# Transposing the split second norm by DMA in a gated cross-attention and expert kernel

## The diff under test

For tiles 0 to 12 ScalarE writes the high float16 part of the normed rows, VectorE their difference from the scaled rows, and ScalarE adds the bias to get the low part; four DMAs on the SyncE queue transpose the two parts, 128 x 128 at a time, into `y2T`. TensorE's transposes and the two copies out of PSUM are left for tiles 13 to 15. Logits and ranks are one tile further back in TensorE's order, the loads of experts 2 to 7 are set between the transposing DMAs, VectorE chooses after the residual rather than before it, and TensorE waits for the copies of the rest rows ahead of tile 2 rather than in it.

```diff
+    TURNED = NT - 3
...
+        y2_hl = late[:, 0:2 * D].bitcast(F16).rearrange("p (b s d) -> p b s d", b=2, s=2)
+        y2_rest = late[:, 2 * D:4 * D].rearrange("p (b d) -> p b d", b=2)
...
-            for e in range(WS, NE):
-                sp.wait_ge(wT_lo_done, KD * (e - WS + 1))
-                load_expert(e)
+            for i in range(TURNED):
+                sp.wait_ge(y2_ready, i + 1)
+                if i >= 2:
+                    sp.wait_ge(logits_ready, i - 1)
+                for part in range(2):
+                    for k in range(KD):
+                        sp.dma_start(y2T[:, i % 2, part, k, :], y2_hl[:, i % 2, part, k * P:(k + 1) * P],
+                                     transpose=True).then_inc(y2T_loaded[i % 2], 16)
+                e = (i + 3) // 2
+                if i % 2 and e < NE:
+                    sp.wait_ge(wT_lo_done, KD * (e - WS + 1))
+                    load_expert(e)
...
+            def norm2_high(i, b):
+
+                row = root2(i, b)
+                if not below(i, 2):
+                    act.wait_ge(y2T_loaded[b], 64 * (i // 2))
+                nc.scalar.activation(y2_hl[:, b, 0, :], row[:, 0:D], ACT.Identity, bias=row[:, R_NMR:R_NMR + 1],
+                                     scale=row[:, R_RS:R_RS + 1]).then_inc(y2_hi_done, 1)
+
+            def norm2_low(i, b):
+                row = xr[:, bass.ds(i, 1), :].rearrange("p a d -> p (a d)")
+                act.wait_ge(y2_rest_done, i + 1)
+                if not below(i, 2):
+                    act.wait_ge(y2T_loaded[b], 64 * (i // 2))
+                nc.scalar.activation(y2_hl[:, b, 1, :], y2_rest[:, b, :], ACT.Identity,
+                                     bias=row[:, R_NMR:R_NMR + 1]).then_inc(y2_ready, 1)
...
+            def weight_step(s, m, h):
+                norm2_high(s, m % 2)
+                weight_high(s, m // KD, m % KD, h + 1)
+                norm2_low(s, m % 2)
...
+            def y2_low(i, b):
+                row = xr[:, bass.ds(i, 1), :].rearrange("p a d -> p (a d)")
+                dve.wait_ge(y2_hi_done, i + 1)
+                if not below(i, 2):
+                    dve.wait_ge(y2_ready, i - 1)
+                nc.vector.scalar_tensor_tensor(out=y2_rest[:, b, :], in0=row[:, 0:D], scalar=row[:, R_RS:R_RS + 1],
+                                               in1=y2_hl[:, b, 0, :], op0=ALU.mult, op1=ALU.subtract).then_inc(y2_rest_done, 1)
...
             def step(s, u):
-                choose(s - 2)
-                y2T_low(s - 1, 1 - u)
                 residual(s, u)
                 residual_scale(s, u)
+                choose(s - 2)
+                y2_low(s, u)
...
-            def logits(i, b):
-                pe.wait_ge(y2T_lo_done, i + 1)
+            def logits(i, b, uses):
+                if isinstance(i, int) and i >= TURNED:
+                    pe.wait_ge(y2T_lo_done, i - TURNED + 1)
+                else:
+                    pe.wait_ge(y2T_loaded[b], 64 * uses)
...
-            def step(s, u):
+            def step(s, u, uses):
                 attend(s, u, range(4))
-                ranks(s - 3)
-                logits(s - 2, u)
-                attend(s, u, range(4, 10))
-                y2_transposes(s - 1, 1 - u)
-                attend(s, u, range(10, NS))
-
-            attend(2, 0, range(7))
-            y2_transposes(0, 0)
+                ranks(s - 4)
+                logits(s - 3, 1 - u, uses)
+                attend(s, u, range(4, NS))
+
+            pe.wait_ge(p_lo_ready, NS)
             pe.wait_ge(rest_ready, 80)
-            attend(2, 0, range(7, NS))
-            logits(0, 0)
-            y2_transposes(1, 1)
-            attend(3, 1, range(9))
-            logits(1, 1)
-            attend(3, 1, range(9, 11))
-            ranks(0)
-            y2_transposes(2, 0)
+            attend(2, 0, range(NS))
+            attend(3, 1, range(11))
+            logits(0, 0, 1)
             attend(3, 1, range(11, NS))
             attend(4, 0, range(6))
-            ranks(1)
-            logits(2, 0)
-            attend(4, 0, range(6, 11))
-            y2_transposes(3, 1)
-            attend(4, 0, range(11, NS))
+            ranks(0)
+            logits(1, 1, 1)
+            attend(4, 0, range(6, NS))
```

More of the change, by code:

```diff
@@ L258, in bass_flamingo_gated_block @@
             "c_ready x1_done b6_done b2_done bsd_ready brs_done bnmr_ready")
-        y2_ready, y2T_ready, y2T_hi_done, y2T_lo_done = sems("y2_ready y2T_ready y2T_hi_done y2T_lo_done")
+        y2_ready, y2_hi_done, y2_rest_done, y2T_ready, y2T_hi_done, y2T_lo_done = sems(
+            "y2_ready y2_hi_done y2_rest_done y2T_ready y2T_hi_done y2T_lo_done")
+        y2T_loaded = [sem(f"y2T_loaded{b}") for b in range(2)]
         logits_ready, lg_done, lmax_done, wsel_done, wmax_done, onehot_ready, signed_ready, seen_ready = sems(
@@ L573, in y2T_out, with root2 @@
             def y2T_out(i, b):
-                act.wait_ge(y2T_ready, i + 1)
-                if not below(i, 2):
-                    act.wait_ge(logits_ready, i - 1)
+                n = i - TURNED
+                act.wait_ge(y2T_ready, n + 1)
+                act.wait_ge(logits_ready, i - 1)
                 nc.scalar.activation(y2T[:, b, 0, :, :], ps[:, T_BANKS[0], 0:D].rearrange("p (k t) -> p k t", k=KD),
                                      ACT.Copy).then_inc(y2T_hi_done, 1)
-            def norm2(i, b):
+            def root2(i, b):
                 act.wait_ge(b2_done, i + 1)
@@ L583, in norm2 @@
                 act.wait_ge(bnmr_ready, i + 1)
-                if not below(i, 2):
-                    act.wait_ge(y2T_ready, i - 1)
-                row = xr[:, bass.ds(i, 1), :].rearrange("p a d -> p (a d)")
+                return xr[:, bass.ds(i, 1), :].rearrange("p a d -> p (a d)")
+            def norm2(i, b):
+                row = root2(i, b)
+                if i < TURNED + 2:
+                    act.wait_ge(y2T_loaded[b], 64 * (i // 2))
+                else:
+                    act.wait_ge(y2T_ready, i - 1 - TURNED)
                 nc.scalar.activation(y2[:, b, :], row[:, 0:D], ACT.Identity, bias=row[:, R_NMR:R_NMR + 1],
                                      scale=row[:, R_RS:R_RS + 1]).then_inc(y2_ready, 1)
+            def norm2_high(i, b):
+                row = root2(i, b)
+                if not below(i, 2):
[6 more added lines that the diff above has]
+                if not below(i, 2):
+                    act.wait_ge(y2T_loaded[b], 64 * (i // 2))
+                nc.scalar.activation(y2_hl[:, b, 1, :], y2_rest[:, b, :], ACT.Identity,
+                                     bias=row[:, R_NMR:R_NMR + 1]).then_inc(y2_ready, 1)
             def slot_norm(n):
@@ L609, in step @@
             def step(s, u):
[L610 to L615, removed]
+                norm2_high(s, u)
+                norm2_low(s, u)
+            step(0, 0)
+            step(1, 1)
             weight_high(0, 0, 0, 1)
@@ L621, in _ @@
             weight_high(3, 1, 1, 1)
[L622 to L625, removed]
+            def weight_step(s, m, h):
+                norm2_high(s, m % 2)
+                weight_high(s, m // KD, m % KD, h + 1)
+                norm2_low(s, m % 2)
+            for s in range(4, TURNED):
+                weight_step(s, s % 4, s // 4)
+            for s in range(TURNED, NT):
+                if s > TURNED:
+                    y2T_out(s - 1, (s - 1) % 2)
+                norm2(s, s % 2)
+                weight_high(s, s % 4 // KD, s % KD, s // 4 + 1)
             act.wait_ge(gscale_ready, 3)
@@ L856, in residual_scale @@
                                                in1=row[:, R_RS:R_RS + 1], op0=ALU.mult, op1=ALU.mult).then_inc(bnmr_ready, 1)
+            def y2_low(i, b):
[5 more added lines that the diff above has]
+                                               in1=y2_hl[:, b, 0, :], op0=ALU.mult, op1=ALU.subtract).then_inc(y2_rest_done, 1)
             def y2T_low(i, b):
-                dve.wait_ge(y2T_hi_done, i + 1)
+                dve.wait_ge(y2T_hi_done, i - TURNED + 1)
                 nc.vector.tensor_tensor(y2T[:, b, 1, :, :], ps[:, T_BANKS[0], 0:D].rearrange("p (k t) -> p k t", k=KD),
@@ L985, in _ @@
             residual(1, 1)
+            y2_low(0, 0)
             residual_scale(1, 1)
-            y2T_low(0, 0)
+            y2_low(1, 1)
             dve.wait_ge(consts_ready, 11 + NE + GROUP + 1)
             dve.wait_ge(w_ready, KH + 3)
[L990 to L993, removed]
+            step(2, 0)
             step(3, 1)
@@ L997, in _ @@
             folded_bias()
-            with dve.Fori(3, NT // 2) as h:
+            with dve.Fori(3, TURNED // 2) as h:
                 step(2 * h, 0)
                 step(2 * h + 1, 1)
+            for s in range(TURNED // 2 * 2, TURNED):
+                step(s, s % 2)
+            residual(TURNED, TURNED % 2)
+            residual_scale(TURNED, TURNED % 2)
+            choose(TURNED - 2)
+            y2T_low(TURNED, TURNED % 2)
+            residual(NT - 2, 0)
```

(46 more changed lines are left out.)

## What the kernel has to compute

```python
def xattn(enc, dec):                     # context, normalised tokens
    a_t = softmax(einsum('bed,btd->bet', enc, dec), axis=-1)   # over tokens
    return einsum('bet,bed->btd', a_t, enc)

def ffn(x, gate_w, gate_b, expert_w, expert_b, out_w, out_b):
    idx = argmax(x @ gate_w + gate_b, axis=-1)
    all_out = einsum('td,edh->teh', x, expert_w) + expert_b
    sel = all_out of expert idx
    return sel @ out_w + out_b

x = x + tanh(g_xattn[0]) * xattn(ctx_1024, layernorm(x))
x = x + tanh(g_ffn[0]) * ffn(layernorm(x), ...)
```

## Where the time went without the edit

| | |
|---|---|
| time, median of 3 runs | 217.44 us (217.43 to 217.51) |
| profiled execution | 217.24 us, span 215.5 us |
| granted TensorE clock | 0.994 |
| busy: TensorE, VectorE, ScalarE, GpSimd | 92%, 75%, 52%, 71% of the span |
| share of the chain that ended last: TensorE, VectorE | 64%, 15% |
| stage of token tiles 2 to 15 | about 96 to 162 us of the span |

### Profiler output for the unedited kernel

How to read it: one execution, slowest core, us unless ns; L and a number is a source line. 1 busy time by engine, 2 the same in 40 slices (tenths; PEclk the granted TensorE clock), 3 DMA queues, 4 the chain that set the end, 5 groups by cost and what they waited for, 6 DMA issues and landing times.

```text
span 215.5 us, 5128 instructions
## 1 busy us (share of the span) xinstructions
PE 198.8 (92%) x1526; PEld 140.6 (65%) x1526; DVE 161.9 (75%) x514; ACT 113.0 (52%) x173; POOL 153.1 (71%) x200
## 2 busy tenths in 40 slices
PE   1989899999999999989999999999999999999960
PEld 1846344444444445868888888988999888687620
DVE  1796778898999989975977867766676894787650
ACT  2267795877778777836234354333445334654400
POOL 2469958979999766792968768888878810077773
PEclk9999999999999999999999999999999999999997
DMA  5999999993000230010024132330413214466421
GB/s 162 370 309 345 330 285 291 306 305 104 0 0 0 86 108 0 3 62 2 14 86 127 35 114 61 114 122 25 122 41 94 90 51 102 110 210 177 131 91 49
DMA packets 24700, 27.11 MB, mean 126 GB/s; under 512 B 2644, under 2 KB 23080, under 8 KB 24682
## 3 DMA queue, kind: packets, MB, share of 16 engines
q1 hardware_dynamic: 22730, 22.40, 35.3%
q0 software_dynamic: 1680, 4.22, 5.5%
q10 hardware_dynamic: 272, 0.26, 0.4%
HBM read 12.65 MB, written 13.76 MB: 123 GB/s over the span
## 4 chain that ended last, share of the span: by engine, by line
PE 64%; DVE 15%; POOL 7%; ACT 5%; issue 4%; DMA 2%; POOLq 1%; DVEq 0%; SPq 0%; ACTq 0%
PE ps L1153 21%; PE ps L1052 17%; PE ps L1129 10%; PE ps L1288 6%; DVE smax L728 2%; DMA xr<-in_x_dram 2%; PE ps L1266 2%; ACT prob L544 2%; PE ps L1067 2%; POOL p_lo L401 2%; PE ps L1163 2%; PE ps L1279 2%; PE ps L1039 1%; POOL cT_hi L397 1%; POOL ow_lo L441 1%
## 5 line engine op out<-in xcount | busy, mean ns | idle before, releaser
L1153 PE MATMUL ps<-cT_hi,p_hi 128*128 128x256 f16 x208 | 56.2, 273 | 0.8 <-DVE p_lo L770 0.8
L1153 PE MATMUL ps<-cT_hi,p_lo 128*128 128x256 f16 x194 | 52.9, 273 | 0.0
L1153 PE MATMUL ps<-cT_lo,p_hi 128*128 128x256 f16 x194 | 52.8, 272 | 0.0
L544 ACT ACTIVATE prob<-ps,nbias 128x2048 f32<-128x2048 f32 (+1 forms) x13 | 25.6, 1967 | 15.7 <-DVE nbias L731 12.8
L476 POOL TENSOR_SCALAR stage<-stage 128x512 f32<-128x512 f32 x16 | 23.9, 1494 | 13.9 <-ACT p_hi L564 7.9
L497 POOL DMA_INDIRECT out_dram<-p_lo x19 | 18.7, 986 | 19.9 <-DVE p_lo L971 14.4
L728 DVE TENSOR_REDUCE smax<-ps 128x2048 f32 (+2 forms) x12 | 27.5, 2291 | 5.3 <-PE ps L1052 3.8
L547 ACT ACTIVATE p_hi<-prob 128x2048 f32 (+2 forms) x13 | 24.8, 1911 | 1.3
L1052 PE MATMUL ps<-yT_hi,cT_hi 128*128 128x512 f16 (+1 forms) x88 | 22.7, 380 | 1.0 <-ACT prob L544 1.0
L1153 PEld LDWEIGHTS ps<-cT_hi,p_hi 128*128 128x128 f16 (+1 forms) x208 | 20.2, 97 | 3.7 <-DVE p_lo L770 1.1
L1052 PE MATMUL ps<-yT_hi,cT_lo 128*128 128x512 f16 (+1 forms) x88 | 22.6, 379 | 0.0
(11 more groups left out here) (184 smaller groups left out, 468.3 us busy)
## 6 DMA issues: line engine op xcount, KB each, us to landing
sorted_rows<-empty SPq DMA_DIRECT2D x4, 2201.5 KB, 21.5
stage<-in_L_ffn_expert_w_t_dram SPq DMA_DIRECT2D x8, 512.0 KB, 4.1
p_lo<-sorted_rows SPq DMA_DIRECT2D x19, 129.5 KB, 2.2
xr<-in_x_dram SPq DMA_DIRECT2D x3, 512.0 KB, 6.5
ctx<-in_ctx_dram SPq DMA_DIRECT2D x1, 1536.0 KB
stage<-in_ctx_t_dram SPq DMA_DIRECT2D x1, 768.0 KB, 8.7
stage<-in_ctx_t_dram SPq DMA_DIRECT2D x1, 577.0 KB, 9.4
xr<-in_x_dram SPq DMA_DIRECT2D x2, 256.0 KB, 4.1
```

The costliest lines, as they stand in the source:

```text
L544: nc.scalar.activation(prob[0:r, b, :], ps[0:r, 4 * b:4 * b + 4, :].rearrange("p a c -> p (a c)"), ACT.Exp, bias=nbias[0:r, bass.ds(j, 1)] ...
L1153: ins = nc.tensor.matmul(ps[:, C_BANKS[b], 0:D], left[0:right.shape[0], j, bass.ds(i * P, P)], right, start=j == 0 and m == 0, stop=j == N ...
```

## Forecast, written ahead of the run

The prediction took TensorE alone as the bound between about 124 and 162 us, with the transposing DMAs hidden. Its sum was 217.4 - 2.9 - 1.2 + 0.3 = 213.6 us, range 211.8 to 218.5 us.

## On the chip

Run time went up by 8.5%.

The changed kernel takes 235.97 us (median of 4 runs, 235.16 to 237.94) against 217.47 us in the same comparison: ratio 1.085, 95% interval 1.079 to 1.090. The profiled execution has a span of 234.0 us, 18.5 us more than before, and a mean granted clock of 0.972 in place of 0.994.

A forecast was written before the change was run, and what follows sets the result against it.

The forecast's parts named there:

- the condition: Four transposing DMAs per token tile on the SyncE queue take under 4.36 us together, so their latency should be hidden.
- The 9 us: Transposed rows are wanted some 9 us after they are ready, two tiles later, so the transposing DMAs' latency should be hidden.
- The prediction's strongest rival: SyncE queue works transposes singly, 1.25 us or more each: 5.0 us a tile, 5.5 us added, 223 us; slower overall 0.21.
- The 2.9 us of TensorE's transposes: Taking the second norm's transposes of 13 tiles off TensorE, 0.22 us each, saves 2.9 us.
- the 4.36 us forecast: Time of a steady token tile after the change, in place of 4.58 us, in which ScalarE, VectorE and GpSimd fit.
- The 1.2 us expected back in tiles 3 to 7: About half of 2.3 us too much there returns, with logits one tile later and no mid-tile wait for the norm.
- 0.3 was put: Cost in us of waiting for the rest rows, now ahead of all of tile 2.

## Afterwards

### Why the prediction was wrong

The forecast was 213.6 us, with a range of 211.8 to 218.5 us; measured were 236.0 us, against 217.5 before. The cause of the loss is the time that the SyncE queue spends on each transposing DMA: 1.23 us by the median, 1.32 us with the gaps and a few long ones, and no more for four times the bytes. Four for each token tile and half an expert load make 5.6 us a tile, where TensorE needs 4.4; the queue was busy with them from 99.7 to 173.9 us almost without a pause. The kernel took 236.0 us; with the same 128 KB of a tile transposed by one DMA in place of four it took 217.5 us, and that one held the queue 1.19 us. With the four as plain copies of the same bytes, 0.60 us each and no transposition, so that the gate read other values, it took 219.0 us. With only the two high parts transposed, and the low parts left out of the logits, it took 219.0 us as well. What the queue does in the 1.23 us no run shows.

**The price of the new operation was left open, and the wrong side of it was taken for likely.** The prediction said that no row shows a transposing DMA, that the result is wanted some 9 us later, and that the latency should be hidden if the four take under 4.36 us together. It then put nothing for them into its sum and gave a faster kernel 0.73. No row bore out the condition. The 9 us argue about latency: the last transpose landed 2.3 us after its issue, which alone would have been hidden. What counts in a steady loop is how long each instruction holds its queue, four times a tile. That term was not in the sum; it is 5.3 us a tile, and 5.6 with the loads.

**The way to a slower kernel was named with its mechanism and given too small a price.** The prediction's strongest rival said that the queue works the transposes one after another at 1.25 us or more, and gave 223 us. The median is 1.23 us; but the price counted neither the loads of experts on the same queue (0.68 us each, every second tile) nor the gaps and long instructions, and set 5.0 us a tile against the 4.58 of before, where the queue's floor is 5.6. The kernel had 5.7 us a tile where the one with a single DMA has 4.36: 13 x (5.7 - 4.36) = 17.4 us. That is what the traces show: the last of the 52 is issued 73 us after the first and lands 2.33 us later, and the logits of tile 12 come at 175.05 us. With one DMA for each tile they come at 157.38 us:

```profile
157.38 0.17 PE L1237 MATMUL ps<-gw_hi,ctx 128*128 128x8 f16 x1
```

These 17.7 us are nearly all of the 18.5. TensorE's clock adds little. The granted clock was 0.83 over each of the stretches 106 to 116, 156 to 166 and 176 to 186 us: within each it was 0.50, the level of 1.2 GHz, for some 3.4 us, where single attention products took 422 ns in place of 273, and 1.00 in the rest. Shortly before each, TensorE had waited 3.0, 1.9 and 1.9 us for a transposed tile. Two of the three fell while the queue was the limit. Behind it, from the logits of tile 12 to the last attention product of tile 15 it took 5.0 us against 3.3 us with one DMA, but the logits of tile 15 followed after 11.3 us against 10.7 us: 0.6 us.

**The buffers were no cause.** With four buffers for source and result in place of two the kernel took 235.7 us. With the expert loads moved to GpSimd it took 235.7 us too: the queue then waited 4.6 us more for the norm. ScalarE's norm waited 12.4 us for transposing DMAs to leave its buffer there, so the round trip of two buffers seems to lie close behind the queue as a limit, and taking a little from the queue alone gives nothing. Both edits together, which would show it, were not run.

**The 2.9 us of TensorE's transposes were right as work and did not reach the end.** With one DMA a tile the steady tiles took the 4.36 us forecast:

```profile
126.98 4.17 PE ps L1214 x38
131.33 4.17 PE ps L1214 x38
135.69 4.17 PE ps L1214 x38
```

The stage as a whole began 0.7 us later in this profiled execution: VectorE's residual of tile 0, ahead of all that the change touches, came at 96.27 us against 95.59 before. Counted from it, the residual of tile 14 (156.22 us against 157.93) was 2.4 us sooner than before. But that of tile 15 (163.09 us against 162.50) was only 0.1 us sooner: VectorE makes two choices between the residuals of tiles 14 and 15, where it made one before, and sat idle for 1.4 us in the second of them, for the ranks of tile 12, which TensorE makes late in tile 15. The logits of tile 15 stood at 168.11 us against 168.06 before, 0.6 us sooner counted in the same way, and by the median time nothing of the lead was left.

**The 1.2 us expected back in tiles 3 to 7 came and went again.** Also with one DMA a tile, VectorE took 24.9 us from the residual of tile 2 to that of tile 7, against 25.1 before, where the forecast had 22.8 (25.1 less five transposes of 0.22 us and less the 1.2 us). From tile 2 to 3 it was 1.6 us quicker, from tile 3 to 6 it was 1.5 us slower. TensorE was idle 0.7 us for the rest rows ahead of them (0.3 was put), and the expert loads stood between the transposes on a queue that works in order:

```profile
SPq L322 <- POOL prob L491: 7.0, 2, 4.9
```

These are its waits for GpSimd's low weights, 7.0 us in two. They kept back one transpose: that of tile 2 was ready at 108.00 us and issued at 109.04. More came of the landing:

```profile
116.71 5.34 DMA ctx<-ctx
122.10 0.30 PE ps L1237 x6
```

The three transposes that were issued 0.5, 1.0 and 2.1 us behind an expert load landed 4.1, 5.3 and 5.2 us after their issue, against 2.4 us by the median, and TensorE waited 1.3 us for the second. With the rest rows awaited later and the ranks of tile 12 moved ahead, the kernel took 217.1 us (0.9961 of before, 0.9926 to 0.9997) against 217.5 us (1.0005, 0.9971 to 1.0039), and TensorE waited for two such landings in place of one. So no run shows that the order of the work costs anything, and the cause of the missing 4 us stays open in part: two places where the lead goes are seen in the traces, and no run gave it back.

The Trainium skill, Advanced Engine Details and Errata, X-Bar Transpose (TRN2), says that transposing DMAs are as fast on this chip as regular ones. In this case that agrees for the time to landing (128 KB transposed within SBUF landed in 2.4 us, a plain 129.5 KB load from DRAM in 2.3) and not for the queue, 1.23 us against 0.60 for the same 32 KB. The Trainium skill, DMA: Bandwidth & Descriptors, Rules for kernel authors, says to make one large transfer of many small ones; here that was worth 18.5 us.

### What to carry to other kernels

A transfer hidden behind two tiles of work can still set the pace: multiply the time that each instruction holds its queue by the number per turn of the loop, add what else stands on the queue, with gaps and stragglers, and compare that with the loop's period before speaking of latency. Where the cost is per instruction, make one DMA of the four. And work taken off the busiest engine shows at the end only if the last turns of the loop, and the engines that feed them, move up as well. When two traces are compared to within a microsecond, count from a point ahead of the change: equal code before it differed by 0.7 us here.

### What the runs showed of the hardware

- A transposing DMA from SBUF to SBUF holds the SyncE queue 1.23 us for 128 x 128 float16 and 1.19 us for 128 x 512; a plain copy of 128 x 128 holds it 0.60 us.
- In the changed kernel four of the 52 small ones take 1.8 to 2.2 us (2185 ns at most) and one expert load 1.63 us. These five begin at 107.3, 125.8, 141.0, 155.5 and 170.4 us, 14 to 19 us apart; why, the traces do not show.
- The large one lands 2.4 us after issue by the median, and 4.1 to 5.3 us after it when an expert load of 512 KB was issued 0.5 to 2.1 us before it.
- The mean granted clock fell from 0.994 to 0.972 once TensorE waited for 11 tiles: three stretches of some 3.4 us went at 0.50, each soon after a wait of 1.9 to 3.0 us.
